# Earlier statistics and a three-way split of the first normalised rows in a two-layer convolution kernel

**Trace summary.** One profiled execution on the slowest core, in us unless ns is written; L12 is line 12 of the kernel. 1 busy time (PEld: TensorE's weight loads), 2 busy tenths in 40 slices (PEclk: granted clock), 3 DMA queues, 4 the chain that ended last, 5 costly groups with the idle time before them and its releaser, 6 DMA issues.

```text
span 2590.3 us, 65600 instructions
## 1 busy us (share of the span) xinstructions
PE 2425.9 (94%) x27876; PEld 1972.0 (76%) x27876; DVE 1790.0 (69%) x3219; ACT 1262.3 (49%) x2194; POOL 706.8 (27%) x952
## 2 busy tenths in 40 slices
PE   1899999999999999999999999999999999999987
PEld 1497786968869597795978869698795978869686
DVE  2386776867767676676867857677776867758655
ACT  1255463644635455354644636456363644636444
POOL 3515132041511315122141411415132141320410
PEclk8899999999999999999999999999999999999989
DMA  9606336071451805427062450805427063360402
GB/s 261 190 2 178 85 94 168 14 213 37 115 147 41 222 2 149 113 63 200 14 196 54 115 148 28 225 11 154 108 71 192 14 180 70 103 160 14 119 1 66
DMA packets 221702, 280.79 MB, mean 108 GB/s; under 512 B 15588, under 2 KB 212708, under 8 KB 212964
## 3 DMA queue, kind: packets, MB, share of 16 engines
q1 hardware_dynamic: 219680, 275.05, 39.3%
q10 hardware_dynamic: 1732, 1.54, 0.2%
HBM read 209.42 MB, written 67.11 MB: 107 GB/s over the span
## 4 chain that ended last, share of the span: by engine, by line
PE 78%; DVE 13%; ACT 3%; issue 3%; SPq 2%; DMA 0%; DVEq 0%; ACTq 0%
PE pw L1036 15%; PE pw L1055 14%; PE ps L962 9%; PE ps L1023 7%; PE ps L1107 7%; DVE u L631 6%; PE ps L968 5%; PE ps L1080 4%; DVE s_x L619 4%; PE ps L978 3%; PE pw L881 3%; PE pw L946 2%; PE pw L918 2%; PE pw L902 2%; PE pw L912 1%
## 5 line engine op out<-in xcount | busy, mean ns | idle before, releaser
L1036 PE MATMUL pw<-fwd,xp 100*128 100x100 f32 x4096 | 556.8, 283 | 11.0 <-DVE s_x L619 5.7
L419 POOL TENSOR_TENSOR pairs<-s_x 128x504 f32<-128x504 f32 (+1 forms) x272 | 279.4, 1027 | 1049.1 <-DMA s_x<-in_x_dram 836.5
L1036 PEld LDWEIGHTS pw<-fwd,xp 100*128 100x128 f32 x4096 | 522.3, 200 | 22.8 <-DVE s_x L619 10.0
L619 DVE COPY s_x<-pw 64x400 f32<-64x400 f32 x768 | 439.6, 572 | 136.1 <-PE pw L1036 127.2
L771 ACT COPY xp<-ps 100x512 f32<-100x512 f32 x512 | 297.8, 585 | 295.9 <-PE ps L1023 294.9
L1055 PE MATMUL pw<-wf,s_x 128*128 128x128 f32 x3200 | 395.1, 279 | 8.6 <-issue 8.6
L1055 PEld LDWEIGHTS pw<-wf,s_x 128*128 128x128 f32 x3200 | 371.2, 192 | 12.0 <-issue 11.2
L799 ACT COPY u<-pw 128x512 f32<-128x512 f32 (+1 forms) x416 | 235.2, 569 | 281.3 <-PE pw L1055 281.3
L567 DVE TENSOR_TENSOR xr<-ps,xr 128x512 f32<-128x512 f32 x256 | 172.0, 682 | 269.2 <-PE ps L978 269.2
L631 DVE TENSOR_TENSOR u<-ps,u 100x512 f16<-100x512 f32 x512 | 313.3, 682 | 47.4 <-ACT u L810 44.5
L1023 PE MATMUL ps<-ident,s_x 128*100 128x128 f32 x2048 | 329.5, 290 | 11.7 <-DVE s_x L600 11.7
(11 more groups left out here) (82 smaller groups left out, 2495.1 us busy)
## 6 DMA issues: line engine op xcount, KB each, us to landing
xr<-in_x_dram SPq DMA_DIRECT2D x64, 1024.0 KB, 16.2
out_dram<-xr SPq DMA_DIRECT2D x64, 1024.0 KB, 10.2
s_x<-in_x_dram SPq DMA_DIRECT2D x496, 128.0 KB, 3.0
xp<-in_x_dram SPq DMA_DIRECT2D x128, 256.0 KB, 5.2
u<-in_x_dram SPq DMA_DIRECT2D x128, 256.0 KB, 5.2
wf<-in_p_w_dram SPq DMA_DIRECT2D x1, 3200.0 KB, 12.4
xr<-in_q_w_dram SPq DMA_DIRECT2D x1, 3200.0 KB, 19.5
s_x<-in_x_dram SPq DMA_DIRECT2D x16, 96.0 KB, 2.5
```

What stands on the lines that cost most here:

```text
L419: pool.tensor_tensor(two[:, :, 1:W - 1], dst[:, :, 0:W - 2], dst[:, :, 2:W], ALU.add).then_inc(pool_step, 1)
L619: ins = dve.tensor_copy(dst, src[:, v])
L1036: ins = pe.matmul(pw[(m // 2) % 2][:, m % 2, PX * j:PX * j + PX], px[m % 2][0:PX, P * j:P * j + P], fwd[0:PX, :], start=True, stop=True)
```

**Old kernel.**

| what | value |
|---|---|
| time, median of 3 runs | 2595.34 us (2573.27 to 2605.55) |
| the profiled execution: time, span | 2592.12 us, 2590.3 us |
| PE busy | 2425.9 us, 94% of the span |
| DVE busy | 1790.0 us, 69% |
| ACT busy | 1262.3 us, 49% |
| POOL busy | 706.8 us, 27% |
| chain that ended last, by engine | PE 78%, DVE 13%, ACT 3%, issue 3% |
| L567, addition of one bank, DVE | 256 of 682 ns |
| L496, row statistics, DVE | 512 of 677 ns |
| mean granted TensorE clock | 0.963 of full speed |

**Task.**

```python
def _gn(v, G=32, eps=1e-5):
    g = v.reshape(B_, G, C_ // G, H_, W_)
    m = jnp.mean(g, axis=(2, 3, 4), keepdims=True)
    s = jnp.var(g, axis=(2, 3, 4), keepdims=True)
    return ((g - m) / jnp.sqrt(s + eps)).reshape(v.shape)

x = x + _L0_conv_ref(_gn(x), L0_conv_conv_w, L0_conv_conv_b, L0_conv_bias)
x = x + _L1_conv_ref(_gn(x), L1_conv_weight_re, L1_conv_weight_im)
```

**Change tried.** In `convolved`, the two row statistics of a pair of banks come directly behind the pair's second addition, instead of between the two additions of the following pair. Of the first nine rows, VectorE normalises three instead of five, ScalarE four (rows 3 to 6 instead of 5 to 8), and GpSimd two (rows 7 and 8), which it did not touch before. VectorE computes its rows as (x - mean) * scale instead of x * scale + shift, and no longer waits for the shift. The semaphore counts move by GpSimd's additional step.

```diff
@@ -257,7 +257,8 @@
         XH_CHUNKS = C // 4
         XH_BUFS = 12
         BANDS = [M_TILE + 1, 3 * M_TILE + 1, 5 * M_TILE + 1, HALF]
-        DVE_ROWS = 5
+        DVE_ROWS, ACT_ROWS = 3, 4
+        TOP = DVE_ROWS + ACT_ROWS
         PADS = 31
         LAST = TRIPS - 1
         MIXED_AFTER = [3, 6, 9, 12]
@@ -386,7 +387,7 @@
             return 2 * (n + 1) + sum(m <= n for m in PAD_CHUNKS) + max(0, n + 1 - DVE_BOXES)
 
         BOX_STEPS = steps_to(GCHUNKS - 1)
-        POOL = BOX_STEPS + 6 + len(BANDS) - 1
+        POOL = BOX_STEPS + 7 + len(BANDS) - 1
 
         def box_chunk(n):
 
@@ -438,11 +439,15 @@
                 pool.memset(xn[:, 0:PADS, 0:1], 0.0).then_inc(pool_step, 1)
                 pool.memset(xn[:, 0:PADS, W + 1:W + 2], 0.0).then_inc(pool_step, 1)
                 pool.memset(xn[0:C, 0:1, 1:W + 1], 0.0).then_inc(pool_step, 1)
+                pool.wait_ge(pool_step, upto(it, u, POOL, BOX_STEPS + 3))
+                apart(pool)
                 pool.wait_ge(norm_ready, upto(it, u, 2, 2))
+                pool.tensor_scalar(xn[:, TOP + 1:BANDS[0] + 1, 1:W + 1], xr[u][:, TOP:BANDS[0], :],
+                                   sm[1][:, 6:7], sm[1][:, 8:9], ALU.mult, ALU.add).then_inc(pool_step, 1)
                 pool.wait_ge(tb_ready, upto(it, u, TB_ALL, 2))
                 for b in range(1, len(BANDS)):
                     top, end = BANDS[b - 1], BANDS[b]
-                    pool.wait_ge(pool_step, upto(it, u, POOL, BOX_STEPS + (3 if b == 1 else 5 + b)))
+                    pool.wait_ge(pool_step, upto(it, u, POOL, BOX_STEPS + (4 if b == 1 else 6 + b)))
                     apart(pool)
                     pool.tensor_scalar(xn[:, top + 1:end + 1, 1:W + 1], xr[u][:, top:end, :],
                                        sm[1][:, 6:7], sm[1][:, 8:9], ALU.mult, ALU.add).then_inc(pool_step, 1)
@@ -450,11 +455,11 @@
                         if more:
 
                             pool.wait_ge(uu_full, upto(it, u + 1, 1, 1))
-                        pool.wait_ge(pool_step, upto(it, u, POOL, BOX_STEPS + 4))
+                        pool.wait_ge(pool_step, upto(it, u, POOL, BOX_STEPS + 5))
                         apart(pool)
                         pool.memset(xn[:, PADS:HALF + 2, 0:1], 0.0).then_inc(pool_step, 1)
                         pool.memset(xn[:, PADS:HALF + 2, W + 1:W + 2], 0.0).then_inc(pool_step, 1)
-                        pool.wait_ge(pool_step, upto(it, u, POOL, BOX_STEPS + 6))
+                        pool.wait_ge(pool_step, upto(it, u, POOL, BOX_STEPS + 7))
                         apart(pool)
                         pool.memset(xn[C:P, HALF + 1:HALF + 2, 1:W + 1], 0.0).then_inc(pool_step, 1)
 
@@ -566,23 +571,20 @@
                     dst = xr[u][:, 8 * j + par:8 * j + 8:2, :]
                     dve.tensor_tensor(dst, ps[2 * (j % 2) + par][:, :].rearrange("p (r w) -> p r w", w=W), dst,
                                       ALU.add).then_inc(conv_done, 1)
-                    if par == 0 and j:
-
-                        dve.wait_ge(conv_done, upto(it, u, CONV_FILLS, n))
-                        rowstats(xr[u], 2 * j - 2)
-                        rowstats(xr[u], 2 * j - 1)
-                dve.wait_ge(conv_done, upto(it, u, CONV_FILLS, CONV_FILLS))
-                rowstats(xr[u], 14)
-                average(1, rowstats(xr[u], 15))
+                    if par:
+
+                        dve.wait_ge(conv_done, upto(it, u, CONV_FILLS, n + 1))
+                        rowstats(xr[u], 2 * j)
+                        last = rowstats(xr[u], 2 * j + 1)
+                average(1, last)
 
                 spread(it, u, 1)
                 variance(it, u, 1)
                 scale(it, u, 1).then_inc(norm_ready, 1)
-                dve.wait_ge(norm_ready, upto(it, u, 2, 2))
-                sc, sh = sm[1][:, 6:7], sm[1][:, 8:9]
-                dve.tensor_scalar(xn[:, 1:DVE_ROWS + 1, 1:W + 1], xr[u][:, 0:DVE_ROWS, :], sc, sh, ALU.mult, ALU.add
+                mean, sc = sm[1][:, 9:10], sm[1][:, 6:7]
+                dve.tensor_scalar(xn[:, 1:DVE_ROWS + 1, 1:W + 1], xr[u][:, 0:DVE_ROWS, :], mean, sc, ALU.subtract, ALU.mult
                                   ).then_inc(xn_top, 1)
-                dve.tensor_scalar(xn[C:P, 0, 1:W + 1], xr[u][0:C, HALF - 1, :], sc[0:C], sh[0:C], ALU.mult, ALU.add
+                dve.tensor_scalar(xn[C:P, 0, 1:W + 1], xr[u][0:C, HALF - 1, :], mean[0:C], sc[0:C], ALU.subtract, ALU.mult
                                   ).then_inc(xn_top, 1)
 
             def gather(it, u, n):
@@ -596,7 +598,7 @@
                 dve.wait_ge(xn_top, upto(it, u, 2, 2))
                 need = min(HALF, M_TILE * th + M_TILE + 1)
                 band = min(b for b in range(len(BANDS)) if BANDS[b] >= need)
-                dve.wait_ge(pool_step, upto(it, u, POOL, BOX_STEPS + (3 + band if band < 2 else 6 + band)))
+                dve.wait_ge(pool_step, upto(it, u, POOL, BOX_STEPS + (4 + band if band < 2 else 7 + band)))
                 dve.tensor_copy(tb[n % 2].rearrange("p (t y x) -> p t y x", t=8, y=N_FREQ),
                                 windows(M_TILE * th, M_TILE * tw)).then_inc(tb_ready, 1)
 
@@ -746,7 +748,7 @@
 
                 act.wait_ge(norm_ready, upto(it, u, 2, 2))
                 sc, sh = sm[1][:, 6:7], sm[1][:, 8:9]
-                act.activation(xn[:, DVE_ROWS + 1:BANDS[0] + 1, 1:W + 1], xr[u][:, DVE_ROWS:BANDS[0], :], ACT.Identity,
+                act.activation(xn[:, DVE_ROWS + 1:TOP + 1, 1:W + 1], xr[u][:, DVE_ROWS:TOP, :], ACT.Identity,
                                bias=sh, scale=sc).then_inc(xn_ready, 1)
                 act.activation(xn[0:C, HALF + 1, 1:W + 1], xr[u][C:P, 0, :], ACT.Identity, bias=sh[C:P],
                                scale=sc[C:P]).then_inc(xn_ready, 1)
```

**Estimate beforehand.** TensorE sets the pace, waiting once per image. An earlier gather (7 to 8 us) and the last image's statistics (about 1 us) sum to about -9 us; shorter half clock adds -4 us: 2582 us, range 2556 to 2602.

**After the run.** The kernel now needs 0.57% less time.

| | before | changed |
|---|---|---|
| time, median of 20 executions each, taken side by side | 2590.84 us (2573.27 to 2605.55) | 2576.86 us (2556.09 to 2588.95) |
| ratio, 95% interval | | 0.9943 (0.9922 to 0.9964) |
| span of the profiled execution | 2590.3 us | 2586.2 us |

The changed kernel is 14 us faster, 0.6%, clear of the noise. A single execution strays by some 15 us to either side, so the two profiled executions, 4.1 us apart, do not measure the gain; they serve to show where each image's time goes.

What follows compares the result with a forecast made beforehand.

Steps and rivals of the forecast that it cites:

- the shorter way: From the shift to an image's first gather: 0.5 us less, 14 or 15 times, 7 to 8 us in all.
- The statistics hide behind TensorE's own work: Statistics moved forward free about 1.2 us on VectorE, hidden except in the last image, which adds about 1 us.
- The gather starts 0.5 us earlier: Ahead of the first transposes: VectorE's gather starts at about 286.83 instead of 287.37, set by ScalarE's four rows.
- 15 times that is 7 to 8 us of gain: TensorE's wait for the gather, in 15 of 16 images: 14 or 15 times 0.5 us is won.
- The half clock ends sooner in some images, worth 4 us: Behind the wait TensorE runs at half clock; a shorter gap may end that sooner, another -4 us, with large scatter.
- The way it could have ended slower: GpSimd's new rows and VectorE's rows hinder each other: gather 0.5 us later, half clock about 1 us longer per image, about 2618 us.

Runs made afterwards that it cites:

- split and subtraction alone: Changed kernel with the old order of the statistics, leaving the three-way split of the first rows and the subtraction of the mean: 2577.12 us, ratio 0.9960 to before.
- statistics alone: Kernel before with only the row statistics moved directly behind each pair's additions: 2593.57 us against 2587.75 us, ratio 1.0008.

**Why the prediction came out right, and where its reasons did not.**

The forecast was 2582 us in a range of 2556 to 2602, some 13 us less than 2595; measured were 14 us less. **The main cause is TensorE's clock: the first gather (the copy on VectorE that TensorE's first transposes of an image wait for) comes 0.39 us earlier, the idle gap ahead of these transposes falls from 0.78 to 0.38 us or to nothing, and the half clock around it (a granted clock of 0.50) lasts less long, 150 instead of 181 us in all.** In the changed kernel with two of the products that only occupy TensorE taken out and all else left, which opens the gap again to 0.83 us, the time is 2594.32 us, ratio 1.0012 (0.9985 to 1.0039), and the gain is gone. In the kernel before with two such products more, which fills the gap, the time is 0.9969 (0.9946 to 0.9992) of before, with no part of the change in it.

| kernel | idle gap | mean clock of all executions | us at half clock, 2 x (1 - clock) x time | ratio to before |
|---|---|---|---|---|
| before, gap filled | 0.33 us | 0.9736 | 136 | 0.9969 |
| changed | 0.38 us | 0.9709 | 150 | 0.9943 |
| split and subtraction alone | 0.38 us | 0.9701 | 154 | 0.9960 |
| before | 0.78 us | 0.9651 | 181 | 1 |
| statistics alone | 0.78 us | 0.9628 | 193 | 1.0008 |
| changed, gap opened | 0.83 us | 0.9598 | 209 | 1.0012 |

The gap is the one where the clock was still full; where it had fallen before, TensorE came late and had a shorter gap or none. Within 35 executions of the kernel before, a line through time against half clock rises by 0.47 us per us. The 31 us less of half clock times 0.47 are 14.6 us, about the measured gain. That line is a correlation. What shows the cause is the two runs above, and a count over images in which the number of the occupying products is the same and the gap is not. Of the kernels measured, three have the old gap (before, the earlier statistics alone, before with GpSimd's last band in pieces) and three the new one (changed, split and subtraction alone, changed with the pieces). The mean clock of the 12 us behind the first gather is 0.60 or less in 16 of 45 images with the old gap and in 5 of 45 with the new one.

The two runs with more and fewer products are not pure tests of the gap, since they also change what TensorE does ahead of it. By 0.47 us per us, the 45 us less of half clock with two products more would be worth 21 us, and 8 us were gained; the trace shows two things that can have taken the rest, the additional products running at half clock ahead of late transposes, and four gathers that wait for GpSimd. The 28 us more with two products fewer would cost 13 us, and 3 us were lost, so some 10 us are left there for the shorter way and the missing products (both estimates from the line).

Point by point:

- **The statistics hide behind TensorE's own work: right.** Alone they gave a ratio of 1.0008 (0.9983 to 1.0033). The mean product came 0.13 us earlier, and about 1.2 us earlier in the last image, where 1 us was forecast.
- **The gather starts 0.5 us earlier: right in kind, a little less in size.** Measured were 0.39 us (4.54 to 4.15 us from mean product to gather). Three rows on VectorE took 0.67 us (forecast 0.6), two on GpSimd 0.56 us (forecast 0.3). VectorE, and not ScalarE, ended last, 0.11 us behind it. The forecast's own numbers would have said so: a start 0.1 us earlier, 0.6 us, and the single row of 0.34 us end just behind ScalarE.
- **15 times that is 7 to 8 us of gain: this step failed.** It takes the wait's length as time won, although what follows the gather also had to come earlier. The 15 waits counted were not one per image either: in the trace of the kernel before, ten of the first 15 images waited for 0.78 us ahead of their first transposes and one for 0.27 us, three of the 15 waits lie at later transposes, and one is the last image's. Two things then stop the gain. In images where the clock had fallen before the gather, TensorE was late and did not wait. And in seven images of the changed kernel a later gather met GpSimd's last band and took 2.83 to 3.14 us instead of 0.58; the way from mean product to first spectral product is 31.05 to 31.08 us in these seven and in one more. With that band cut into three pieces placed between gathers, the changed kernel fell to 0.9900 (0.9871 to 0.9929) of before, some 11 us below its own time. The same pieces in the kernel before gave 0.9963. At equal half clock the changed kernel as it stands is not faster than before: 2576.8 - 0.47 x 150 = 2506 us against 2589.6 - 0.47 x 181 = 2505 us (means of the executions). The images say the same: at equal half clock the way is 0.5 us shorter than before where the half clock was of middle length (31.50 to 30.99 us), 0.25 us where it was long (33.03 to 32.78 us), and 1.2 us longer in the seven images with the blocked gather, where it was short (29.89 to 31.06 us). So the shorter way gave next to nothing in the changed kernel as it stands, though not because it is worth nothing.
- **The half clock ends sooner in some images, worth 4 us: the right mechanism, mis-sized.** It was worth about 14 us: the mean clock in the 12 us behind the gather went from 0.71 to 0.82. The Trainium skill, "TensorE: Matmul & The Clock Gate", Part 1, section "What's actually happening", says that the throttled state is the default and that activity releases it. The runs agree with that rule in direction: the kernels with a gap of 0.8 us had more half clock (181 to 209 us) than those with 0.3 to 0.4 us (136 to 154 us).
- **The way it could have ended slower, GpSimd and VectorE hindering each other: it happened, but at another place.** Not at the new rows (0.56 us, done before the others), but at the old last band, and it cost some 11 us of a gain that would have been larger.

The total was therefore right by luck: two errors cancelled, some 8 us too much for the shorter way and some 10 us too little for the clock. What stays open is why the clock falls at a different moment from one image to the next, from 2.4 us ahead of the first gather to 0.6 us behind it in the kernel before, though the instructions are the same. How long it stays low goes with that moment.

**What to carry to other kernels.**

A short idle gap of TensorE can cost more than its length when the clock falls around it: read the granted clock in the stretch behind the gap, and try the two cheap tests (fill the gap without shortening the path, and open it again with the path kept) before crediting the path. Such a test adds or removes work of TensorE as well, so compare the time at half clock too, and check in the trace that the gap came out as meant. When work on VectorE is brought forward, look at what GpSimd is doing at its new time; a long GpSimd operation on on-chip memory can hold a short VectorE copy until it ends, and cut into pieces that start behind the copies it costs far less. With a gain of half a per cent and a clock that differs from execution to execution, compare dozens of executions and their mean clock, not two profiles.

**What the runs showed of the hardware that was not expected.**

- The clock can fall while TensorE shows as busy all the time. In the changed kernel's second image PE is busy for 2.00 of 2.00 us in 295 to 297 and in 297 to 299, with products of 32 columns and of 128 columns on the identity, and the clock goes from a mean of 0.90 to 0.50 at that place. TensorE's last idle time ahead of it is 0.24 us, at 291. The gap then is not what starts every half clock, and in 11 of this kernel's first 15 images the clock fell ahead of the gather; with a larger gap it lasted longer.
- Cutting one GpSimd operation of 2.79 us into pieces of 1.20, 1.20 and 1.09 us, with more GpSimd time in all (738.1 instead of 718.0 us), made the changed kernel some 11 us faster.
- GpSimd's 256 elements a partition took 0.56 us where 2048 took 2.04 us: about 0.35 us of it does not scale with the size (an estimate: 2.04 - 0.56 = 1.48 us for 1792 elements, 0.21 us for 256). It gives 1.20 us for 1024 elements and 2.78 us for 2944; measured were 1.20 and 2.79 us.
